# Attention maxima as two rows of the shifted scores' operands, sent by ScalarE's transfers

## The edit

The maxima are turned straight from `mneg` into a free part of the bank `psO`. VectorE parts them into a high and a low half (`mxT`, 16 heads by 2 by 128). ScalarE issues two transfers per lap that lay them as rows 96 and 97 of `qm`; the same rows of `kp` hold ones, so that `shift` is one product of 98 rows. The transfers of sequence s+1 are issued behind the first exponent of lap s. The two early fills move from SyncE to ScalarE, the loads of `qp` and `kp` are issued apart, and `project` writes to `psO`.

```diff
 
 
 PAIR_BUFFERS = 3
+MAX_ROW = 96
 PAIR_LOADS = 16 * 6
 
 
-def load_pair(m, sp, n, b):
-
-    for side, parts in ((m.qp[b], (0, 1, 0)), (m.kp[b], (2, 2, 3))):
+def load_pair(m, sp, n, b, sides="qk"):
+
+    for name, side, parts in (("q", m.qp[b], (0, 1, 0)), ("k", m.kp[b], (2, 2, 3))):
+        if name not in sides:
+            continue
         for r, a in enumerate(parts):
             sp.dma_start(side[32 * r:32 * r + 32].bitcast(F32),
                          m.qk_dram[a, :, bass.ds(n * PAIR, PAIR)].rearrange("(g r) t -> r g t", g=HG)
...
 def attention_loads(m, ctx):
 
-    m.qp, m.kp = ([m.sb(f"{x}{b}", [96, HG, PAIR], F32R, ctx) for b in range(PAIR_BUFFERS)]
-                  for x in ("qp", "kp"))
+    m.qp = [m.sb(f"qp{b}", [96, HG, PAIR], F32R, ctx) for b in range(PAIR_BUFFERS)]
+    m.kp = [m.sb(f"kp{b}", [MAX_ROW + 2, HG, PAIR], F32R, ctx) for b in range(PAIR_BUFFERS)]
     m.pair_in = m.sems(*(f"a_pair{b}" for b in range(PAIR_BUFFERS)))
-    m.qm = [m.sb(f"qm{b}", [96, HG, 4, PAIR], F32R, ctx) for b in range(2)]
+    m.qm = [m.sb(f"qm{b}", [MAX_ROW + 2, HG, 4, PAIR], F32R, ctx) for b in range(2)]
     m.qm_in = m.sems("a_qm_in0", "a_qm_in1")
+    m.max_in = m.sems("a_max_in0", "a_max_in1")
     m.qk_out = m.sems("p_qk_out0", "p_qk_out1")
     m.zeroed = m.sem("a_zeroed")
...
 
+def send_max(m, act, s, rows, ready, shifted):
+
+
+    to, half = m.qm[(s // 2) % 2], slice((s % 2) * P, (s % 2 + 1) * P)
+    if s >= 4:
+        act.wait_ge(shifted, HG * (s - 3))
+    for w in range(2):
+        act.wait_ge(ready, 2 * s + w + 1)
+        act.dma_start(to[MAX_ROW + w:MAX_ROW + w + 1, :, :, half].rearrange("o g j k -> o (g j) k").bitcast(F32),
+                     rows[:, w, :].bitcast(F32)).then_inc(m.max_in[s % 2], 16)
...
+
+def max_landed(engine, m, s):
+
+    engine.wait_ge(m.max_in[s % 2], 32 * (s // 2 + 1))
...
-        mxT = two("mxT", [P, 4, P], F32R)
+        mxT = two("mxT", [HEADS, 2, P], F32R)
...
             @block.sync
             def _(sp):
-                for k in range(PAIRS):
-                    ahead = k + 1
-                    if 2 <= ahead < PAIRS:
-                        if ahead >= PAIR_BUFFERS:
-                            sp.wait_ge(shifted, HG * 2 * (ahead - PAIR_BUFFERS + 1))
-                        if ahead % 2 == 0:
-                            sp.wait_ge(m.qk_out[ahead // 2 % 2], 16 * (ahead // 4 + 1))
-                        load_pair(m, sp, ahead, ahead % PAIR_BUFFERS)
+                sp.wait_ge(m.qk_out[1], 16)
+                load_pair(m, sp, 2, 2)
+                for k in range(1, PAIRS):
+                    if PAIR_BUFFERS <= k + 1 < PAIRS:
+                        sp.wait_ge(shifted, HG * 2 * (k + 2 - PAIR_BUFFERS))
+                        load_pair(m, sp, k + 1, (k + 1) % PAIR_BUFFERS, "k")
                     if k >= 2:
                         sp.wait_ge(shifted, HG * 2 * (k - 1))
                         load_masked(m, sp, k)
-                    if k in (2, 3):
-                        fill_region(m, sp, EARLY_FILLS + k - 2)
+                    if k + 2 < PAIRS:
+                        sp.wait_ge(scored, HG * 2 * (k + 3 - PAIR_BUFFERS))
+                        if k % 2 == 0:
+                            sp.wait_ge(m.qk_out[(k + 2) // 2 % 2], 16 * ((k + 2) // 4 + 1))
...
-
-                def part_max(s):
-                    p = s % 2
-                    pool.wait_ge(maxed, HG * (s + 1))
-                    wait(pool, turned, s - 1)
-                    hi, lo = (xm[p][:, :, :, w] for w in range(2))
-                    mine = mneg[p][:].rearrange("p g j -> p j g")
-                    nc.gpsimd.tensor_copy(hi.bitcast(F32R), mine).then_inc(link, 1)
-                    pool.wait_ge(link, s + 1)
-                    nc.gpsimd.tensor_tensor(lo, mine, hi, ALU.subtract).then_inc(parted, 1)
 
...
                 def maximum(s, g):
                     if g == 0:
-                        wait(dve, parted, s - 1)
+                        wait(dve, turned, s - 1)
                     dve.wait_ge(scored, HG * s + g + 1)
                     nc.vector.tensor_reduce(mneg[s % 2][:, g, :], ps1[:, g % 2, :].rearrange("p (j k) -> p j k", j=4),
                                             AX_X, ALU.max, negate=True).then_inc(maxed, 1)
 
                 def spread_max(s):
                     dve.wait_ge(turned, s + 1)
-                    wait(dve, shifted, HG * (s - 1))
-                    nc.vector.tensor_tensor(mxT[s % 2][0:32], bc(psM[0:32, 0:P].unsqueeze(1), 32, 4, P),
-                                            bc(m.const[0:32, C_MASK:C_MASK + 4].unsqueeze(2), 32, 4, P),
-                                            ALU.mult).then_inc(mxT_done, 1)
+                    if s >= 2:
+                        max_landed(dve, m, s - 2)
+                    hi, lo = (mxT[s % 2][:, w, :] for w in range(2))
+                    mine = psO[0:HEADS, s % 2 ^ 1, MAXIMA]
+                    nc.vector.tensor_copy(hi, mine).then_inc(mxT_done, 1)
+                    dve.wait_ge(mxT_done, 2 * s + 1)
+                    nc.vector.tensor_tensor(lo, mine, hi.bitcast(F32), ALU.subtract).then_inc(mxT_done, 1)
 
                 def invert(s):
                     dve.wait_ge(mixed, s + 1)
                     nc.vector.reciprocal(rec[s % 2][:], psO[:, s % 2, P:2 * P]).then_inc(made, 1)
 
                 def divide(s):
-                    dve.wait_ge(made, s + 1)
+                    dve.wait_ge(made, s + 2)
                     wait(dve, projected, s - 1)
                     nc.vector.tensor_tensor(oT[s % 2][:], psO[:, s % 2, 0:P], rec[s % 2][:], ALU.mult).then_inc(divided, 1)
 
                 def keep(s):
                     dve.wait_ge(projected, s + 1)
-                    nc.vector.tensor_tensor(m.X3[:, s, :], psW[:, 0:P], m.X3[:, s, :], ALU.add).then_inc(kept, 1)
-
-                for g in range(HG):
-                    ins = nc.vector.tensor_copy(selr[:, g, :], bc(m.const[:, C_SEL + g:C_SEL + g + 1], P, P))
-                ins.then_inc(cleared, 1)
+                    nc.vector.tensor_tensor(m.X3[:, s, :], psO[:, s % 2, BY_WO], m.X3[:, s, :], ALU.add).then_inc(kept, 1)
+
+                for b in range(PAIR_BUFFERS):
+                    ins = nc.vector.memset(kp[b][MAX_ROW:MAX_ROW + 2].bitcast(F32), 1.0)
+                ins.then_inc(made, 1)
                 for g in range(HG):
                     maximum(0, g)
                 for g in range(HG):
-                    if g == 2:
-                        dve.wait_ge(cleared, 2)
+                    if g == 1:
                         spread_max(0)
                     maximum(1, g)
...
+                    if s + 1 < SEQS:
+                        spread_max(s + 1)
                     if s + 2 < SEQS:
                         maximum(s + 2, 0)
                     if varying is not None:
...
                         index_place(r, dve, placing, post.rank_out)
-                    if s + 1 < SEQS:
-                        spread_max(s + 1)
...
+                send_max(m, act, 0, mxT[0], mxT_done, shifted)
                 for s in range(LAPS):
...
                     norming, scaling, routing = (group(s, k) for k in (7, 8, 9))
                     if s < SEQS:
                         exponent(s, 0)
+                    if s + 1 < SEQS:
+                        send_max(m, act, s + 1, mxT[(s + 1) % 2], mxT_done, shifted)
...
+                    if s in (2, 3):
+                        fill_region(m, act, EARLY_FILLS + s - 2)
...
                             pe.wait_ge(qm_in[(s // 2) % 2], 16 * 12 * (s // 4 + 1))
-                        pe.wait_ge(mxT_done, s + 1)
+                        max_landed(pe, m, s)
                     wait(pe, exped, HG * s + g - 1)
                     nc.tensor.matmul(ps2[:, g % 2, :].rearrange("p (j k) -> p j k", j=4), kp[side(s)][:, g, tok(s)],
-                                     qm[(s // 2) % 2][:, g, :, tok(s)], start=True, stop=False)
-                    nc.tensor.matmul(ps2[:, g % 2, :], selr[:, g, :], mxT[s % 2][:].rearrange("p j k -> p (j k)"), start=False, stop=True
-                                     ).then_inc(shifted, 1)
+                                     qm[(s // 2) % 2][:, g, :, tok(s)], start=True, stop=True).then_inc(shifted, 1)
 
                 def turn_max(s):
-                    pe.wait_ge(parted, s + 1)
-                    wait(pe, mxT_done, s)
-                    nc.tensor.transpose(psM[0:32, 0:P], xm[s % 2][:].rearrange("p j g w -> p (j g w)"), m.ident
+                    pe.wait_ge(maxed, HG * (s + 1))
+                    nc.tensor.transpose(psO[0:HEADS, s % 2 ^ 1, MAXIMA], mneg[s % 2][:].rearrange("p g j -> p (g j)"), m.ident
                                         ).then_inc(turned, 1)
 
                 def mix(s, heads):
...
                         pe.wait_ge(vb_done, s + 1)
-                        wait(pe, divided, s - 1)
+                        wait(pe, kept, s - 1)
                     for j in heads:
```

(71 more changed lines are left out.)

## What the kernel has to compute

```python
B, S, H, DK = 32, 128, 16, 8
q, k, v = split(layernorm(x) @ w_qkv + b_qkv)
scores = einsum('bqhd,bkhd->bhqk', q, k) / sqrt(DK)
attn = softmax(scores, axis=-1)
x = x + einsum('bhqk,bkhd->bqhd', attn, v) @ w_o + b_o
...
logits = layernorm(x) @ gate_w + gate_b        # top 2 of 8 experts for each token
```

## The kernel as it stood

| | before |
|---|---|
| median of 3 runs | 774.41 us (771.04 to 778.38) |
| the profiled execution: time / span | 770.04 us / 768.2 us |
| mean granted TensorE clock | 0.92 |
| TensorE busy over the span | 623.6 us (81%) |
| VectorE busy | 471.8 us (61%) |
| ScalarE busy | 385.9 us (50%) |
| GpSimd busy | 438.8 us (57%) |
| DMA from 380 to 400 us, the stretch of the two fills | 283 GB/s, share 0.99 |
| ScalarE busy from 400 to 540 us | 103.15 of 140 us |
| TensorE busy from 380 to 400 us | 19.53 of 20 us |

### Its profile

The page is one execution under the profiler, slowest core; times in us unless marked ns, Lnnn a source line. Parts: engine busy times, 40 slices in busy tenths (PEclk is TensorE's granted clock), DMA queues, the critical chain, the costliest instruction groups (busy, mean ns, idle before and its releaser), DMA issues. The chain is left out here.

```text
span 768.2 us, 17755 instructions
## 1 busy us (share of the span) xinstructions
PE 623.6 (81%) x5559; PEld 491.2 (64%) x5559; DVE 471.8 (61%) x1514; ACT 385.9 (50%) x841; POOL 438.8 (57%) x573
## 2 busy tenths in 40 slices
PE   5778876986878728877999999999962499999895
PEld 2546445876878726644667666666641399998893
DVE  3535354555555455766687788678645378886674
ACT  4333221444444306876768677777542255665451
POOL 2656652465455678545445777877657245664453
PEclk9999997999999956996999999999995599999999
DMA  7999924655555640855494435353101798886757
GB/s 228 225 235 298 295 62 136 181 157 153 160 168 164 203 175 12 255 200 164 144 255 106 117 84 134 93 133 94 43 29 47 209 285 249 253 253 199 213 179 243
DMA packets 106298, 131.23 MB, mean 171 GB/s; under 512 B 16272, under 2 KB 83888, under 8 KB 106096
## 3 DMA queue, kind: packets, MB, share of 16 engines
q1 hardware_dynamic: 92864, 109.40, 52.0%
q0 software_dynamic: 9088, 18.76, 7.2%
q10 hardware_dynamic: 4272, 2.14, 1.0%
HBM read 80.75 MB, written 49.50 MB: 170 GB/s over the span
## 5 line engine op out<-in xcount | busy, mean ns | idle before, releaser
L948 POOL DMA_INDIRECT expert_rows<-eo,to x78 | 82.9, 1062 | 78.2 <-ACT eo L1094 59.1
L948 POOL DMA_INDIRECT expert_rows<-fo,to x78 | 81.0, 1038 | 78.6 <-DVE fo L2081 56.2
L1735 DVE TENSOR_REDUCE mneg<-ps 128x4 f32<-128x512 f32 x128 | 86.2, 676 | 49.2 <-PE ps L1884 40.4
L1833 ACT ACTIVATE arena<-ps 128x512 f32<-128x512 f32 x128 | 75.4, 590 | 58.1 <-PE ps L1896 57.4
L358 POOL DMA_INDIRECT dispatch_rows<-row,index x64 | 63.0, 984 | 53.4 <-DVE index L339 35.2
L939 PE MATMUL psA<-xh,wh 128*128 128x256 f32 (+1 forms) x234 | 74.7, 319 | 13.9 <-DVE xl L925 13.9
L921 DVE CAST xh<-psT 128x256 fp32r<-128x256 f32 x78 | 32.8, 421 | 82.9 <-remote 37.1
L358 POOL DMA_INDIRECT late_rows<-row,index x64 | 64.1, 1002 | 20.3 <-issue 15.1
L1826 ACT ACTIVATE km<-kp,const 96x512 fp32r<-96x512 f32 x96 | 67.8, 713 | 4.1 <-DMA kp<-qk_parts 1.7
L1884 PE MATMUL ps<-km,qp 96*128 96x512 f32 x128 | 63.7, 504 | 6.4 <-ACT km L1826 3.8
L939 PE MATMUL psA<-xh,wl 128*128 128x256 f32 (+1 forms) x234 | 67.7, 289 | 0.0
(11 more groups left out here) (232 smaller groups left out, 1584.6 us busy)
## 6 DMA issues: line engine op xcount, KB each, us to landing
late_rows<-tail SPq DMA_DIRECT2D x17, 1040.0 KB
wb<-in_W1b SPq DMA_DIRECT2D x29, 578.0 KB
w<-in_W SPq DMA_DIRECT2D x29, 304.0 KB
qk_parts<-qk SPq DMA_DIRECT2D x8, 1024.0 KB, 4.7
qp<-qk_parts SPq DMA_DIRECT2D x48, 128.0 KB
kp<-qk_parts SPq DMA_DIRECT2D x48, 128.0 KB
qm<-qk_parts SPq DMA_DIRECT2D x192, 32.0 KB
arena<-in_W1b SPq DMA_DIRECT2D x10, 578.0 KB
```

What stands on the lines that cost most here:

```text
L948: pool.indirect_dma_start(out=m.ybuf, out_offset=bass.IndirectOffsetOnAxis(ap=to[b][:, a:a + 1], axis=0), in_=out[b][:, a, :], in_offset=N ...
L1735: nc.vector.tensor_reduce(mneg[s % 2][:, g, :], ps1[:, g % 2, :].rearrange("p (j k) -> p j k", j=4), AX_X, ALU.max, negate=True).then_inc( ...
L1833: nc.scalar.activation(prob[s % 2][:, g, :], ps2[:, g % 2, :], ACT.Exp, scale=ATT_SCALE).then_inc(exped, 1)
```

## A guess before measuring

It took TensorE to limit the 32 attention laps: 774.4 - 19 (products saved, net of issues) + 8 (fills) + 2 (start), about 765 us; as part of the fill may hide, it predicted 763 us, range 746 to 779.

## On the chip

The kernel now needs 2.1% more time.

The changed kernel took 788.8 us (median of 10 runs, 778.8 to 794.8), the kernel before, on the same chips, 771.3 us. The ratio is 1.021 with a 95% interval of 1.016 to 1.026: slower, by more than 1% at either end of the interval. The profiled execution of the changed kernel is one of its slow ones (798.24 us, span 796.4 us, mean clock 0.909), so that the profiles lie 28 us apart and the medians 17.5 us.

A forecast was written before the change was run, and what follows sets the result against it.

The forecast's parts named there:

- TensorE as the limit of the laps; 19 us kept of its 31 us: In the 32 attention laps: dropping four 512-column products per lap frees about 31 us of TensorE; 19 us remain after issues.
- Issue at 0.9 us per lap, half of it hidden: On ScalarE in attention: two added transfer issues cost about 0.9 us per lap, 29 us in all, half in idle time.
- The forecast of 0.4 us lost per lap: In attention laps: of 0.97 us per lap saved on TensorE, 0.6 us was kept after ScalarE's issues.
- The landing, a loop of 3.8 us and shorter than a lap: Exponent, issue, landing, shift, exponent: 0.5 + 0.9 + 2.0 + 0.4 = 3.8 us, within a lap while DMA engines are free.
- 8 us for the fills on ScalarE's queue, 2 us for the start: Two region fills ahead of the next maxima cost about 8 us in waits; the start's bare first landing 2 us.
- Laps of 6.2 us: In attention before the change: laps average about 6.2 us, from 111 exponents as 27.75 laps in about 173 us.
- the way to slower, landings over 5 us at 784 us: If landings behind operand loads exceed 5 us in most laps, the loop sets about 6.5 us laps: 784 us.
- VectorE and GpSimd do not set the end: VectorE's 668 ns spread becomes two small operations and GpSimd's parting goes; neither was expected to set the end.

## Afterwards

### Why the prediction was wrong

The main cause of the measured 17 us is the sending: ScalarE now issues two transfers in every lap, and their cost is more than the selector's product gave back. With the fills back on SyncE the kernel took 784.6 us; with nothing sent as well (and nothing subtracted) 767.3 us; with the same two transfers issued into a tile that nobody reads, and no product waiting for them, 789.0 us. Sending is thus worth 17 to 22 us, with or without TensorE waiting for it. The profiles say where these go. The issues stand behind the first exponent of a lap and put off ScalarE's next instruction by 0.84 us, but laps at the full clock grew by only 0.18 to 0.20 us for it, some 6 us over 32 laps as an estimate. The rest lies in the first eight laps, where the two large fills run (5.5 to 6.0 us), and in later laps in which TensorE was granted the lower of its two clock levels for a part (6.3 to 10.7 us, of which the clock's own price is at most 5.1 to 7.4 us). That sending costs this much is shown by runs; how it divides is read from one profile of each kernel. Not tested apart are whether ScalarE's time or the transfers' own traffic does it, and what brings the lower clock about: the two kernels that send nothing had 6.8 and 14.5 us of it too, so TensorE's lighter load may play a part beside the late exponents.

- **TensorE as the limit of the laps; 19 us kept of its 31 us.** This step failed. It is true that TensorE was busy 151.09 of 160 us before, but busy time includes products that wait in line (one shows 0.40 us while the next starts 0.24 us behind it), and the lap is a chain through two buffers of scores that ScalarE and VectorE empty. From the second exponent to the third it is 1.13 or 1.14 us on average and on to the fourth 1.15 to 1.23 us in every kernel measured, with the selector's product (before) and without it. That is about one mask and one exponent of ScalarE: 0.61 us and 0.49 us from start to start. With nothing sent, the kernel without the products took 767.3 us (ratio 0.998, 0.994 to 1.002) and, with turning and parting back in their old places, 770.4 us (0.996, 0.992 to 0.999). So the 31 us of TensorE were worth 0 to 6 us, not 19; in laps at the full clock they were worth 0.21 to 0.23 us each, not 0.6 with the issues already paid. The prediction had seen that ScalarE works "without a gap" in the middle of a lap and did not draw this from it.
- **No term for TensorE's clock.** It fell out of the sum without a reason. From the third lap on, the attention ran at a granted clock of 1.00 before, while TensorE was busy nearly without a break, and spent 20.5 us at half of it in the changed kernel. A product of 512 columns then shows 0.76 us (at 428.93 us) instead of 0.40 (at 426.57 us). Of laps 9 to 31, the seven that this touched are 7.4 us longer in all than the same laps before, and the 16 others are as long as before. It is not only a matter of these two profiles: the mean clock over the whole program was 0.906 over nine executions of the changed kernel and 0.926 over thirteen of the one before.
- **Issue at 0.9 us per lap, half of it hidden.** The size was too small and the hidden part, in most laps, too. Three issues in 1.68 us are 0.56 us each, which is 1.1 us for two; measured were 0.60 us for one in the median and mostly 1.15 us for two in a row, 44 us over the laps and not 29. Half a microsecond of each pair runs beside the first exponent, and 0.84 us remain. Before, ScalarE idled 15 us just ahead of the second exponents between 380 and 560 us, about 0.55 us per lap, and 32 us just ahead of the first ones, where the issues are not. This leaves about 0.3 us per lap as an estimate, and measured were 0.15 to 0.20 us in laps at the full clock. The forecast of 0.4 us lost per lap was thus not too low for such laps; it had left out what follows when a lap has less time over. With two such issues added to the kernel before and nothing else, the time rose by 8 us (ratio 1.010, 1.006 to 1.015), and in the new layout by 17 to 22 us.
- **The landing, a loop of 3.8 us and shorter than a lap.** Right in its conclusion for most laps. From the first issue to the last arrival it was 4.0 us in the median, not 2.9 (0.9 for the issues and 2.0 for the landing), which still fits into a lap of 6.6 us or more. TensorE waited for a landing in five laps, about 5.5 us in all, and with this wait taken away the kernel took 789.0 us. During the fills the landing took up to 8.8 us, longer than a lap.
- **8 us for the fills on ScalarE's queue, 2 us for the start.** The size came out and its reason did not. The first eight laps took 7.8 us more than before, nearly all in the 4th and 5th, and in one of these TensorE waited 3.7 us for the rows. But with the fills on SyncE these eight laps still took 5.7 us more than before, and the kernel 784.6 us, 4 us less with overlapping intervals. With nothing sent they took no longer than before. So it is the sending beside the fills that costs, from whichever queue they come. At the start the first product waited 0.9 us for its rows.
- **Laps of 6.2 us, and the way to slower, landings over 5 us at 784 us.** A span of 180 us for 27.75 laps makes 6.5 us per lap, and the distance between exponents says 6.6 us, so a lap of 6.5 us was no sign of a slower kernel. The 784 us came near the measured time by luck: landings over 5 us were the case in five of 16 laps, not in most, and the loss is there without a wait of TensorE's for them.
- **VectorE and GpSimd do not set the end.** Borne out: parting at the head of a lap made VectorE wait 31 us, yet undoing it changed nothing that can be measured. Moving the projection behind the totals, where it waits less for VectorE, gave 789.4 us, since the wait went to the next score.

The Trainium skill, DMA: Bandwidth & Descriptors, section "Issuing engines are not separate DMA queues", says that issuing on several engines saves only the sequencer's time, which is usually small beside the transfer. Here two issues took 1.15 us of the 4.0 us to the last arrival, and the engine that paid for them was one that computes.

### What to carry to other kernels

Before counting a removed instruction as time, look at the distance between the same steps of the engine that takes its output: where that distance is the consumer's own work back to back, the producer's saving is worth nothing there, however busy the producer looks. A transfer issued by a computing engine costs that engine time of its own (0.60 us for 8 KB here), which its busy time does not show; part of it is hidden beside the instruction before it, and idle time hides more only if it lies at the same place in the lap. When work is taken from a TensorE that never rests, compare the granted clock lap by lap as well: here the laps that ran at the full clock did not change, and the loss behind the eighth lap was in those that did not. And a mean over all laps can put down to each lap what only a few of them have.

### What was not expected of the hardware

One issue of 16 pieces of 512 bytes held ScalarE's sequencer for 0.51 to 1.92 us, 0.60 us in the median, whether the rows went into one partition of the operand or of a spare tile, and it starts while the exponent before it is still under way. The Trainium skill, Perfetto Trace Analysis, section "DMA Instruction — HWDGE (DVE, Sync)", says that the profiled window of such an instruction holds a wait for a shared descriptor generator, its use and the sequencer's own semaphore increments, and not the movement of the data. The spread agrees with such a wait; no run here isolates it.

A product of 98 rows kept the distance of 0.23 us to the next (469.65 to 469.88 us after), as one of 96 rows had.

In both kernels a maximum and an exponent sometimes start together some 2 us after the products that they wait for, without work on TensorE in between. The timeline of the kernel before:

```profile
454.65 0.50 PE L1884 MATMUL ps<-km,qp 96*128 96x512 f32 x1
...
455.22 0.40 PE L1896 MATMUL ps<-mxT,selr 128*128 128x512 f32 x1
...
456.84 0.69 DVE L1735 TENSOR_REDUCE mneg<-ps 128x4 f32<-128x512 f32 x1 [1.47 <-remote]
...
456.88 0.60 ACT L1833 ACTIVATE arena<-ps 128x512 f32<-128x512 f32 x1 [0.85 <-PE ps L1896]
```

The changed kernel has such a pair at 480.44 and 480.48 us, for products that started at 477.61 and 477.95 us. What holds them is open.
